# Audio tower on one core: the five dummy products of each front step are left out

**Trace summary.** One profiled execution on the slowest core, in us unless ns is written; L12 is line 12 of the kernel. 1 busy time (PEld: TensorE's weight loads), 2 busy tenths in 40 slices (PEclk: granted clock), 3 DMA queues, 4 the chain that ended last, 5 costly groups with the idle time before them and its releaser, 6 DMA issues.

```text
span 896.5 us, 18003 instructions
## 1 busy us (share of the span) xinstructions
PE 715.3 (80%) x5372; PEld 582.9 (65%) x5382; DVE 711.0 (79%) x2286; ACT 577.3 (64%) x1349; POOL 115.4 (13%) x115
## 2 busy tenths in 40 slices
PE   7888873787667777777767999999868989778787
PEld 5766563676666666667655767677656666657676
DVE  5788678889999999999965777777658888666774
ACT  2555366789999999999843566566536666543332
POOL 2111200000000000000003111111116556200000
PEclk8999985788998899999889999999979999779998
DMA  4305000001000000000111000000000000000001
GB/s 155 129 23 200 3 8 6 2 7 9 7 7 7 7 6 6 6 6 3 21 39 36 1 1 0 0 0 0 1 1 1 0 0 1 1 1 1 0 0 48
DMA packets 55670, 16.80 MB, mean 19 GB/s; under 512 B 51344, under 2 KB 53520, under 8 KB 54864
## 3 DMA queue, kind: packets, MB, share of 16 engines
q1 hardware_dynamic: 55632, 16.34, 7.8%
HBM read 6.89 MB, written 1.05 MB: 9 GB/s over the span
## 4 chain that ended last, share of the span: by engine, by line
DVE 36%; PE 25%; issue 14%; ACT 9%; POOL 2%; DVEq 1%; ACTq 0%; POOLq 0%
DVE Ex L909 8%; DVE S L900 3%; PE psum L739 3%; PE psum L1658 3%; DVE S L943 3%; PE psum L711 3%; DVE least L930 2%; DVE Z L927 2%; DVE Wn L1248 2%; DVE wtop L1247 2%; PE psum L1383 2%; PE psum L1094 2%; PE psum L1098 2%; DVE Ex L919 2%; PE psum L1402 2%
## 5 line engine op out<-in xcount | busy, mean ns | idle before, releaser
L711 PE MATMUL psum<-QK,Qd 128*128 (+12 forms) x512 | 99.5, 351 | 34.1 <-DVE top L900 34.1
L711 PEld LDWEIGHTS psum<-QK,Qd 128*128 128x128 f32 x512 | 91.7, 229 | 46.7 <-DVE top L900 30.4
L739 PE MATMUL psum<-PT,Vm 128*128 128x128 f32 (+1 forms) x512 | 97.9, 349 | 10.6 <-issue 5.9
L1223 POOL TENSOR_TENSOR Wn<-Wn,winv 128x1024 f32<-128x1024 f32 x16 | 30.4, 1901 | 492.8 <-DVE winv L1258 492.8
L739 PEld LDWEIGHTS psum<-PT,Vm 128*128 128x128 f32 x512 | 81.1, 205 | 17.8 <-issue 8.9
L808 ACT ACTIVATE Ex<-S,top 128x256 f32<-128x256 f32 (+15 forms) x256 | 80.0, 396 | 17.0 <-DVE top L900 16.8
L818 ACT ACTIVATE Ex<-Ex,scale 128x256 f32<-128x256 f32 (+15 forms) x256 | 78.1, 399 | 11.3 <-DVE Ex L919 11.3
L900 DVE CUSTOM_DVE_ANT_0 S<-psum,causal 128x256 f32<-128x256 f32 (+15 forms) x256 | 61.2, 296 | 24.0 <-PE psum L711 17.0
L909 DVE TENSOR_TENSOR_SCAN Ex<-tables_sb,Ex 128x2176 f32<-128x2176 f32 x16 | 75.0, 4686 | 1.8 <-ACT Ex L808 1.8
L723 PE MATMUL psum<-W,S 128*128 128x128 f32 x384 | 56.5, 306 | 3.5 <-DVE S L943 2.2
L723 PEld LDWEIGHTS psum<-W,S 128*128 128x128 f32 x384 | 51.1, 162 | 5.7 <-DVE S L943 2.6
(11 more groups left out here) (280 smaller groups left out, 1727.9 us busy)
## 6 DMA issues: line engine op xcount, KB each, us to landing
tables_sb<-tables SPq DMA_DIRECT2D x1, 2176.0 KB, 8.3
chunks<-x_chunks SPq DMA_DIRECT2D x16, 128.5 KB, 2.1
Qd<-S SPq DMA_DIRECT2D x2, 1024.0 KB, 4.9
Vm<-S SPq DMA_DIRECT2D x2, 1024.0 KB, 4.6
Qd<-QK SPq DMA_DIRECT2D x128, 8.0 KB
W<-weights SPq DMA_DIRECT2D x1, 1842.0 KB, 12.6
Vm<-V SPq DMA_DIRECT2D x32, 32.0 KB, 2.3
out<-h_all SPq DMA_DIRECT2D x1, 768.0 KB, 3.9
```

What stands on the lines that cost most here:

```text
L711: last = t_.matmul(psum[:, (u * NB + n) % 2, at:at + SPAN[j]], Qd[:, u, j].rearrange("p h q -> p (h q)"), QK[:, bass.ds(b * ROWS, SPAN[j]) ...
L739: last = t_.matmul(psum[:, 6 + u, kb * P:ROWS], vm[kb], mine, start=(h == 0 and kb == 0), stop=(h == H - 1 and kb == 0), skip_group_check= ...
```

**Timings so far.**

| | before |
|---|---|
| median of 3 runs | 900.73 us |
| the profiled execution's own time | 898.46 us |
| its span in the trace | 896.5 us |
| mean granted TensorE clock | 0.921 |
| TensorE busy | 715.3 us (80%) |
| VectorE busy | 711.0 us (79%) |
| ScalarE busy | 577.3 us (64%) |
| dummy products on the page (L205) | 110 recorded, 39.1 us busy, 414 ns mean |

**Reference program.**

```python
h = layernorm(patches(x) @ W.T + b) * gamma + beta        # 16 x 255 x 64
xn = layernorm(h)
low = causal_conv(xn, conv_w) + conv_b
hid = layernorm(low + sqrt_beta**2 * (xn - low) + xn) * ln_w + ln_b
q, k, v = hid @ q_w.T + q_b, hid @ k_w.T + k_b, hid @ v_w.T + v_b
h = h + attention(q, k, v) @ out_w.T + out_b              # softmax of distance-weighted scores
h = h + slice_attention(layernorm(h))
h = h + window_attention(layernorm(h))
h = h + mixture_of_experts(layernorm(h))
```

**Modification.** The five dummy products of a front step are gone. The ten ahead of the first step stay.

```diff
                     def step(b, u, there):
                         if there(-2):
                             qkv(b - 2, u)
-                        fill(SPARE_BANK, 1)
                         if there(0):
                             if type(b) is int and b == 0:
                                 pe.wait_ge(w_vector, STEPS_TO_FOLDED)
                             convolution(b, u)
-                        fill(SPARE_BANK, 1)
                         if there(1):
                             transpose_rows(b + 1, 1 - u, xn, X_BANK, "xn", "xT_sb", "xT")
-                        fill(SPARE_BANK, 1)
                         if there(-1):
                             transpose_rows(b - 1, 1 - u, zn, Z_BANK, "zn", "zT_sb", "zT")
-                        fill(SPARE_BANK, 1)
                         if there(4):
                             tokens(b + 4, u)
-                        fill(SPARE_BANK, 1)
```

**Outcome.** The edit cost 1.9% of the run time.

| | before | after |
|---|---|---|
| median | 901.14 us (4 runs) | 917.10 us (4 runs, 914.54 to 919.65) |
| ratio, 95% interval | | 1.0189 (1.0168 to 1.0209) |
| the profiled execution's own time, its span | 898.46, 896.5 us | 919.65, 917.7 us |
| mean granted TensorE clock | 0.921 | 0.856 |

A forecast was written before the change was run, and what follows sets the result against it. The prediction took VectorE to bound the steady front, with TensorE exceeding it at the low clock. Lost clock +9 us and gain at both ends -3 us sum to +6 us, giving 906.5 us, range 896 to 918 us.

The forecast's parts named there:

- VectorE bounds the steady front, so the removed 1.1 us a step were not on the path: Steady front steps: VectorE sets 5.6 us each, TensorE waits 0.85 us, so removing five dummies (1.1 us) gains nothing.
- At the low level TensorE's 3.65 us become 7.3 us and exceed VectorE's 5.6 us: Steady front steps at 1.2 GHz: TensorE's own work takes 7.3 us, 1.7 us more than VectorE's 5.6 us.
- The mean clock will be about 0.79, the low level 42% of the time; five or six steps will be slow: Front: line through two other stretches, read at 65% busy; of about 19 steps' time five or six slow, +9 us.
- Since TensorE is then busy all the time, the clock may come back sooner: Slow front steps: full TensorE load may restore the clock, so five or six slow steps were taken instead of eight.
- 65% busy, with no gap over about 2 us, keeps the clock at 1.00: Rival for the front: clock stays full, only both ends gain, about 897.5 us; faster by over 0.3% was given 0.2.
- Both ends of the front gain 3 us: First and last front steps: TensorE's order counts there, so the missing dummies save about three steps' worth, -3 us.
- +9 us: Front: cost of the lost clock, five or six slow steps at 1.7 us more than VectorE's 5.6 us.

**Why the direction was right and the size too small.**

The main cause of the measured outcome is TensorE's clock. In the front, where the five dummy products of a step had held it at 1.00 for most of the time (0.82 between 20 and 30 us, 1.00 from 30 to 110 us), it was granted at 0.50, the 1.2 GHz level, from about 10 to 130 us. A steady step then lasted as long as TensorE's own work at that clock, 6.72 us, where VectorE had set 5.6 us. With the five dummies put together at the end of the step, the kernel took 900.09 us against 899.46 us: only their effect on the clock had counted, not their places. With dummies at the old places that stream 64 columns in place of 512, the clock stood at 0.50 from 20 to 130 us and the kernel took 926.17 us.

- "VectorE bounds the steady front, so the removed 1.1 us a step were not on the path." Right: the dummies put back at the end of the step cost no time that can be measured.
- "At the low level TensorE's 3.65 us become 7.3 us and exceed VectorE's 5.6 us." The mechanism was right. The time was 6.72 us, so the excess is 1.1 us a step and not 1.7 us. I had taken TensorE's own work as what a wait and the dummies' start distances leave over, which was 0.3 us too much at full clock.
- "The mean clock will be about 0.79, the low level 42% of the time; five or six steps will be slow." This is the step that failed. It drew a line between two stretches of the attention stage, by TensorE's busy share, and read it at the front's 65%. The clock was at the low level from about 10 us to behind the end of the front, in all ten steady steps and in the last ones too. The line doesn't carry over from one stage to the other: there a busy share of 74% went with 0.86, here a share of 100% went with 0.50. Which property of the front's products makes the difference, their columns, their type or the way that they follow each other, no run separates.
- "Since TensorE is then busy all the time, the clock may come back sooner." Wrong: TensorE was busy for 10.00 of 10 us between 60 and 70 us and the clock stayed at 0.50. In the kernel with dummies in the last twelve of the 22 steps only, it came back after these had begun.
- The rival that "65% busy, with no gap over about 2 us, keeps the clock at 1.00" fell as well. With dummies in the first ten steps only, the clock went from 1.00 to 0.50 within one step behind the last of them, though TensorE's longest idle time there was 1.48 us, and it didn't return before the front was over.
- "Both ends of the front gain 3 us." The first token norm came 1.3 us earlier, of which 0.9 us are four dummies that no longer stood ahead of it. The last steps got 7.9 us longer (20.5 to 28.4 us from the last token norm to the last values of v, which end the front). That goes with the low clock: the stretch took 28.4 us too with dummies in the first ten steps only, 29.3 us with the dummies of 64 columns, and 20.6 us with dummies in the last twelve steps only, which had the clock at 1.00. The prediction had seen that TensorE's order counts there, but had given these steps the gain of the missing products and not the price of the clock. What the missing products alone would gain there at the high level, no run shows.

The account as measured is -1.3 + 9.8 + 7.9 = 16.4 us at the end of the front, of the 16 to 17 us by which the medians and the ratio differ. Here 9.8 us is what the stretch from the first token norm to the last got longer. The forecast was +9 - 3 = +6 us. Its +9 us stand near the 9.8 us by luck, since two errors offset each other: five or six slow steps at 1.7 us had been forecast, and ten came at 1.1 us (from the first to the eleventh product of q and k 67.2 us against 55.7 us). So nearly the whole miss shows up at the two ends, -3 us forecast and +6.6 us measured, and its root is the same step: the low level lasted through the last steps too. The measured 917.1 us lie inside the forecast's range, 896 to 918 us, but close to its upper end.

The Trainium skill, in the page TensorE: Matmul & The Clock Gate, section "What's actually happening", says that the gate sets the clock by "how busy the PE has been recently". If busy is taken as the busy time that a profile shows, the trace agrees with it only in the fall: with dummies in the first ten steps only, TensorE was busy 0.89 of 2.00 us just before the clock fell. It doesn't agree behind it: 10.00 of 10 us busy, 0.50 granted. The measurement decides, and a busy share of 100% is by itself no sign that the clock will rise.

**What to carry to other kernels.**

Don't read the clock that a stretch will get off a busy share measured in another stage with other products; a matmul that nobody waits for can still set the speed of all the others, and a granted clock of 1.00 beside such products is a reason to test what hangs on them. Price the low level for the whole stretch first, and ask in which part TensorE's work has little to hide behind: in this front the last steps lost 7.9 us of 16.4 us. Where dummy products are in doubt, keep them for the first steps in one kernel and for the others in another: here leaving them out of the first ten of 22 steps cost 2.9 us, and out of the last twelve 12.7 us, so those of the last steps are worth most.

**What the runs showed of the hardware.**

- Both operands of a dummy are zero, and yet the clock hung on them: from 30 to 90 us it was 1.00 with 512 columns and 0.50 with 64, in the same places and number.
- The low level was stable under full load: in the kernel without the five dummies the profile has TensorE busy 10.00 of every 10 us at 0.50, from 20 to 90 us. The clock rose between 130 and 132 us, while TensorE ran the attention's score products, with no dummy near.
- The level changed TensorE's own times and not VectorE's: the twelve matmuls of a convolution began and ended within 1.45 us at 1.00 and 2.77 us at 0.50, while VectorE's median of a v copy stayed at 273 ns.
